# Gate and up products of an expert taken in turn, chunk by chunk

## The chip, the cores and the metric

The kernel runs on one core of a Trainium2 chip. The metric is the device time of one execution in microseconds; less is better. The engines of the core run side by side, each through its own instruction stream: PE (TensorE) multiplies matrices, ACT (ScalarE) and DVE (VectorE) do elementwise work, POOL (GpSimd) does the indirect transfers, SP (SyncE) issues the plain ones. They wait for each other through semaphores. "ACTq" and the like in a trace is an engine's sequencer: register loads, branches and the issue of DMAs.

## What is computed

A transformer block over 8 x 512 tokens of width 1024: cross attention, then a mixture of experts. The change touches the second part alone. Cut to that:

```
x2d = layernorm(x).reshape(4096, 1024)
weights, experts = top_k(softmax(x2d @ gate_kernel), 8)      # 8 of 32 experts a token, weights made to sum to 1
for each expert e, rows of its tokens sorted together:
    w0 = rows @ gate_proj[e]                                 # 1024 -> 384
    w1 = rows @ up_proj[e]                                   # 1024 -> 384
    expert_out = (silu(w0) * w1) @ down_proj[e]              # 384 -> 1024
x = x + the expert outputs, weighted and summed for each token
```

All of it is float32. A product is made of three matmuls on parts of its operands: each operand is split into a high part (the value rounded to the matmul's type) and a low part (what the rounding left), and hi x hi, hi x lo and lo x hi are added up in PSUM.

## The kernel before

Four stages follow each other: `compress`, `attend`, `project_and_route` and `run_experts`. The change lies in the last.

`run_experts` walks over tiles of 128 token slots; each tile belongs to one expert, and the tiles of an expert follow each other. This input makes 272 tiles, so 8 or 9 for an expert on average, and 31 times a tile is the last of its expert. Every engine runs its own loop over the tiles, four unrolled to a trip. In one step t:

- PE runs `multiply_in(t)`, the gate and the up product, and then `multiply_out(t-1)`, the down product of the tile before. The tokens, transposed (`xT`, hi and lo, 8 chunks of 128 features), are the stationary operand; the weights move, 384 columns for gate and up, 512 for down. Gate is 8 chunks x 3 matmuls, up as many, down 2 halves x 3 chunks x 3 = 18: 66 matmuls a tile. The gate accumulates in one PSUM bank, up in another, down in two more.
- ACT makes silu of the gate product as soon as it is complete (`g_ok`), issues the four small DMAs that fetch the token numbers of the tile four steps on (`fetch_tokens`), and when the up product is complete too (`u_ok`) takes the high part of the next tile's tokens (`turn(t+1)`, two ACTIVATEs). `xT` exists once, so this can't start while up still reads it. Further on it evacuates a half of the down product and takes the high part of h.
- DVE transposes the gathered tokens of the next tile into `turned`, multiplies silu by the up product (`inner`), takes the low part of the next tokens (`turn`), transposes `inner` into h in 16 small instructions (`turn_inner`), evacuates the other half of the down product and takes the low part of h.
- POOL gathers tokens two tiles ahead and adds results into the output.
- SP loads an expert's weights in six pieces of 768 KB into raw buffers, each as soon as the low part of the same piece of the expert before has been taken.

The weights' hi and lo parts exist once as well. After the last tile of an expert they are overwritten piece by piece: ACT copies the raw piece (high part), DVE subtracts (low part). This is `split`; it runs under a branch on a number from the tile table (`now`), and is skipped in the other steps. Pieces 0 and 1 are the halves of the gate weights, 2 and 3 those of the up weights, 4 and 5 of the down weights. Where the pieces stand in a step:

```
act.activation(silu[:], g_ps[:, 0:M], ACT.Silu).then_inc(silu_ok, 1)
split(*now, t, (0, 1))                       # L1540: gate pieces, while PE multiplies up
    fetch_tokens(*later(k, i, AHEAD))        # L1543
    act.wait_ge(u_ok, t + 1)
    turn(t + 1)
    split(*now, t, (2, 3))                   # L1547: up pieces
```

PE waits for the next tokens' low parts (`x_lo`) before `multiply_in`, and for the two gate pieces (`w_lo`) before the gate product and the two up pieces before the up product. Semaphores alone set the order between engines; within an engine it is the order of the code.

Of the kernel before, what the change touches and what calls it, by code (L numbers as in the profile page):

```python
# [16 lines left out]
P = 128  # L17
# [11 lines left out]
DC = D // P  # L29
# [15 lines left out]
E, TOPK, M = 32, 8, 384  # L45
# [1273 lines left out]
def run_experts(nc, W_g, W_u, W_d, ident_in, quarter_in, x1n, table, tile_table, out):  # L1319
    PIECES, IN, OUT = 6, 4, 2  # L1320
    PIECE = DC * M // 2
    UP, DOWN = DC * M, 2 * DC * M
    W = DOWN + MC * D
    FIRST = 2
    AHEAD = 4
    with ExitStack() as ctx:
# [5 lines left out]
        w = [mem.sb(f"w_{s}", [P, W], F32R) for s in HI_LO]  # L1332
# [3 lines left out]
        rows = [mem.sb(f"rows{i}", [P, QUARTERS], I32) for i in range(UNROLL)]  # L1336
# [13 lines left out]
        w_hi, w_lo = mem.sem("w_hi"), mem.sem("w_lo")  # L1350
# [6 lines left out]
        g_ok, u_ok, silu_ok, inner_ok = (mem.sem(n) for n in ("g_ok", "u_ok", "silu_ok", "inner_ok"))  # L1357
# [36 lines left out]
        def first(k, i, n=1):  # L1394

            return isinstance(k, int) and at(k, i) < n
# [9 lines left out]
        @block.sync  # L1406
        def _(sp):
            sp.dma_start(ident[:], ident_in).then_inc(tiles_in, 16)
            sp.dma_start(quarter[:], quarter_in, allow_slow_non_contiguous=True).then_inc(tiles_in, 16)
            sp.dma_start(tiles[:], tile_table[0:TILES, :].rearrange("(a t) c -> a (t c)", a=1)).then_inc(tiles_in, 16)  # L1410

            def piece(e, q):

                if q < 4:
                    rows = slice(q % 2 * DC // 2, (q % 2 + 1) * DC // 2)
                    return (W_g, W_u)[q // 2][e].rearrange("(c p) n -> p c n", p=P)[:, rows, :]
                return W_d[e].rearrange("(c p) n -> p c n", p=P)[:, :, (q - 4) * BANK:(q - 3) * BANK]

            def load(e, q):
                src = piece(e, q)  # L1420
                sp.dma_start(raw[q][:].rearrange("p (c n) -> p c n", n=src.shape[2]), src).then_inc(raw_in[q], 16)

            def wait_split(e, q):

                if q < IN:
                    sp.wait_ge(w_lo, e * IN + q + 1)
                else:
                    sp.wait_ge(down_lo, e * OUT + q - IN + 1)

            for q in range(PIECES):  # L1430
                if q == FIRST:
                    sp.wait_ge(x_in[0], QUARTERS * 16)
                load(0, q)
            with sp.Fori(0, E - 1) as e:
                after = sp.snap(e + 1)
                for q in range(PIECES):
                    wait_split(e, q)
                    sp.sem_inc(carry, 1)
                    load(after, q)
# [47 lines left out]
        def _(act):  # L1487
# [47 lines left out]
            def step(k, i, final):  # L1535
                t = at(k, i)
                now = following(act, k, i)
                act.wait_ge(g_ok, t + 1)
                act.activation(silu[:], g_ps[:, 0:M], ACT.Silu).then_inc(silu_ok, 1)
                split(*now, t, (0, 1))  # L1540
                if there(i, AHEAD, final):
                    act.wait_ge(rows_ok, t + AHEAD - 1)
                    fetch_tokens(*later(k, i, AHEAD))  # L1543
                if there(i, 1, final):
                    act.wait_ge(u_ok, t + 1)
                    turn(t + 1)
                    split(*now, t, (2, 3))  # L1547
                if not first(k, i):
                    result(*earlier(k, i), t - 1)
                    split(*following(act, *earlier(k, i)), t - 1, (4, 5))  # L1550
                act.wait_ge(h_ok, t + 1)
                if not first(k, i):
                    act.wait_ge(y_ok, t * 2)
                act.activation(hT[0][:], h[:], ACT.Copy).then_inc(h_hi, 1)  # L1554
# [5 lines left out]
        def _(pe):  # L1560
# [3 lines left out]
            def multiply_in(k, i):  # L1564
                t = at(k, i)
                e = number(pe, k, i, 1, E - 1)
                pe.wait_ge(x_lo, t * 2 + 2)
                for m, (ps, start, ok, read) in enumerate(((g_ps, 0, g_ok, silu_ok), (u_ps, UP, u_ok, inner_ok))):
                    if not first(k, i):
                        pe.wait_ge(w_lo, e * IN + m * 2 + 2)  # L1570
                        pe.wait_ge(read, t)
                    for c in range(DC):
                        if first(k, i) and c % 4 == 0:
                            pe.wait_ge(w_lo, m * 2 + c // 4 + 1)
                        mm = split_product(pe, ps[:, 0:M], [a[:, c, :] for a in xT],
                                           [a[:, start + c * M:start + (c + 1) * M] for a in w], c == 0, c == DC - 1)
                    mm.then_inc(ok, 1)

            def multiply_out(k, i):
                t = at(k, i)  # L1580
# [21 lines left out]
        def _(dve):  # L1602
# [68 lines left out]
            def step(k, i, final):  # L1671
# [3 lines left out]
                    transpose(*later(k, i, 1))  # L1675
                if there(i, AHEAD - 1, final):
                    find_rows(*later(k, i, AHEAD - 1))
                split(*now, (0, 1))
                dve.wait_ge(silu_ok, t + 1)
                dve.wait_ge(u_ok, t + 1)  # L1680
                dve.tensor_tensor(inner[:], silu[:], u_ps[:, 0:M], ALU.mult).then_inc(inner_ok, 1)  # L1681
                if there(i, 1, final):
                    turn(t + 1)
                    split(*now, (2, 3))
                turn_inner(t)
                if not first(k, i):
                    result(*earlier(k, i), t - 1)
# [70 lines left out]
```

## Time and profile before

| | before |
|---|---|
| median of 3 runs | 6701.85 us (6701.78 to 6704.06) |
| profiled execution | 6701.34 us |
| its span, first to last instruction | 6699.7 us |
| granted TensorE clock, mean | 0.990 |
| PE busy | 6490.4 us (97%) |
| DVE busy | 4641.7 us (69%) |
| ACT busy | 2601.3 us (39%) |
| POOL busy | 2129.9 us (32%) |
| expert stage, first gate matmul to the last down matmul | 3190.3 to 6685 us |

Times within a trace count from the start of the span. An engine's busy time is the union of its instructions; a matmul's end is modelled, and consecutive matmuls overlap, so their pace is read from one start to the next and not from their durations. "Idle before" is the time in which an engine did nothing before an instruction, with the instruction whose semaphore ended it; for PE, where the modelled end of the last matmul reaches past the next regular start, it shows somewhat less than what is lost.

### The profile page before, as it was taken

To read this page: it belongs to the slowest core of one execution; us is meant where nothing else is said; L and a number is where in the kernel's file an instruction comes from. 1 tells how busy PE (TensorE), PEld (TensorE's weight loads), DVE (VectorE), ACT (ScalarE), POOL (GpSimd) and SP (SyncE) were. 2 spreads that over 40 slices of the span, in tenths; PEclk is the share of its full clock that TensorE was granted. 3 is DMA by queue.
4 is the path that set the end of the run, shared out by engine and by line. 5 is a ranking of instruction groups with operands and counts; after the bars stand their busy time and mean duration, and the time that the engine had idled before them with its cause. 6 is when DMAs were issued, how large, how long until landed. Compare 5 with 4: busy or idle time off the path is not lost.

```text
span 6699.7 us, 119466 instructions
## 1 busy us (share of the span) xinstructions
PE 6490.4 (97%) x32812; PEld 5723.5 (85%) x32813; DVE 4641.7 (69%) x10991; ACT 2601.3 (39%) x4522; POOL 2129.9 (32%) x1999
## 2 busy tenths in 40 slices
PE   7989999999999899997999999999999999999998
PEld 6768888888888788886899999999999999999998
DVE  5657777777777644433777777777778777777776
ACT  3456666666666522221223232222223223332322
POOL 0010000100100023333455555555555555555554
PEclk9999999999999999998999999999999999999999
DMA  6442221222122243332555554555555555554553
GB/s 212 181 162 98 82 89 70 81 96 85 61 83 82 69 143 110 105 102 77 142 119 127 121 138 110 128 121 112 128 121 138 129 120 131 138 142 113 129 121 74
DMA packets 526343, 768.84 MB, mean 115 GB/s; under 512 B 217024, under 2 KB 352321, under 8 KB 526146
## 3 DMA queue, kind: packets, MB, share of 16 engines
q1 hardware_dynamic: 253218, 473.89, 20.7%
q0 software_dynamic: 110016, 292.17, 19.9%
q10 hardware_dynamic: 163040, 1.95, 1.6%
q8 instruction: 33, 0.54, 0.0%
q14 instruction: 36, 0.29, 0.0%
HBM read 527.10 MB, written 250.09 MB: 116 GB/s over the span
## 4 chain that ended last, share of the span: by engine, by line
PE 37%; DVE 8%; issue 4%; ACTq 2%; DVEq 2%; ACT 1%; DMA 0%; POOL 0%; SPq 0%; POOLq 0%
PE d_yps L60 4%; PE d_gate L61 4%; PE d_gate L60 4%; PE d_gate L62 4%; PE d_yps L62 4%; PE d_yps L61 4%; DVE d_h L1642 4%; PE d_up L61 4%; PE d_up L60 4%; PE d_up L62 4%; DVE d_w_lo L67 2%; DVEq L1400 1%; DVE d_xT_lo L67 1%; ACTq L1506 1%; ACTq L1400 1%
## 5 line engine op out<-in xcount | busy, mean ns | idle before, releaser
L1455 POOL DMA_INDIRECT d_x<-x1n,d_rows x1088 | 1168.5, 1074 | 357.6 <-issue 347.4
L1642 DVE STREAM_TRANSPOSE d_h<-d_inner 32x96 f32<-32x96 f32 x4352 | 1171.8, 269 | 54.5
L1465 POOL DMA_INDIRECT out_rows<-d_y,d_slots x272 | 460.1, 1692 | 1354.4 <-issue 981.1
L60 PE MATMUL d_gate<-d_w_hi,d_xT_hi 128*128 128x384 f32 x2176 | 739.3, 340 | 64.9 <-DVE d_xT_lo L67 64.4
L61 PE MATMUL d_gate<-d_w_lo,d_xT_hi 128*128 128x384 f32 x2176 | 737.6, 339 | 0.0
L61 PE MATMUL d_up<-d_w_lo,d_xT_hi 128*128 128x384 f32 x2176 | 736.1, 338 | 0.0
L62 PE MATMUL d_gate<-d_w_hi,d_xT_lo 128*128 128x384 f32 x2176 | 736.1, 338 | 0.0
L60 PE MATMUL d_up<-d_w_hi,d_xT_hi 128*128 128x384 f32 x2176 | 734.8, 338 | 0.0
L62 PE MATMUL d_up<-d_w_hi,d_xT_lo 128*128 128x384 f32 x2176 | 734.3, 337 | 0.0
L60 PE MATMUL d_yps<-d_w_hi,d_hT_hi 128*128 128x512 f32 x1632 | 647.6, 397 | 14.3 <-DVE d_hT_lo L67 13.2
L1514 ACT ACTIVATE d_xT_hi<-d_turned 128x512 fp32r<-128x512 f32 x544 | 313.8, 624 | 883.6 <-PE d_up L62 676.6
L61 PE MATMUL d_yps<-d_w_lo,d_hT_hi 128*128 128x512 f32 x1632 | 643.7, 394 | 0.0
L62 PE MATMUL d_yps<-d_w_hi,d_hT_lo 128*128 128x512 f32 x1632 | 643.7, 394 | 0.0
L1629 DVE STREAM_TRANSPOSE d_turned<-d_x 128x1024 f32<-128x1024 f32 x272 | 338.6, 1245 | 307.8 <-issue 277.7
L1554 ACT ACTIVATE d_hT_hi<-d_h 128x384 fp32r<-128x384 f32 x272 | 143.0, 526 | 1043.1 <-DVE d_h L1642 1043.1
L778 ACT ACTIVATE b_probs<-b_probs,b_nmax 128x512 f32<-128x512 f32 x512 | 371.0, 725 | 369.5 <-DVE b_nmax L847 367.6
L60 PEld LDWEIGHTS d_gate<-d_w_hi,d_xT_hi 128*128 128x128 f32 x2176 | 409.9, 188 | 88.9 <-DVE d_xT_lo L67 41.7
L847 DVE CUSTOM_DVE_ANT_0 b_probs<-b_scores,b_mask 128x512 f32<-128x512 f32 x512 | 350.7, 685 | 127.5 <-PE b_scores L693 124.7
L1681 DVE TENSOR_TENSOR d_inner<-d_silu,d_up 128x384 f32<-128x384 f32 x272 | 150.1, 552 | 410.7 <-PE d_up L62 410.7
L60 PE MATMUL c_acc<-c_wo_hi,c_oT_hi 128*128 128x512 f32 x1024 | 405.2, 396 | 22.3 <-DVE c_wo_lo L67 22.0
L1085 POOL DMA_INDIRECT table<-c_entry,c_slot x256 | 247.7, 967 | 552.3 <-DVE c_slot L1284 476.6
L61 PEld LDWEIGHTS d_gate<-d_w_lo,d_xT_hi 128*128 128x128 f32 x2176 | 410.0, 188 | 10.1
(238 smaller groups left out, 14834.6 us busy)
## 6 DMA issues: line engine op xcount, KB each, us to landing
d_raw<-in_L_ffn_gate_proj SPq DMA_DIRECT2D x64, 768.0 KB, 6.2
d_raw<-in_L_ffn_up_proj SPq DMA_DIRECT2D x64, 768.0 KB, 6.8
d_raw<-in_L_ffn_down_proj SPq DMA_DIRECT2D x64, 768.0 KB
outT<-b_out SPq DMA_DIRECT2D x129, 256.0 KB, 2.0
c_raw<-outT SPq DMA_DIRECT2D x124, 256.0 KB, 5.0
b_qc_hi<-qcT_hi SPq DMA_DIRECT2D x32, 768.0 KB, 4.3
b_qc_lo<-qcT_lo SPq DMA_DIRECT2D x32, 768.0 KB, 5.8
d_tokens<-table ACTq DMA_DIRECT2D x1088, 0.5 KB
```

The costliest lines, as they stand in the source:

```text
L60: pe.matmul(out, lhsT_hi, rhs_hi, start=start, stop=False)
L61: pe.matmul(out, lhsT_hi, rhs_lo, start=False, stop=False)
L62: return pe.matmul(out, lhsT_lo, rhs_hi, start=False, stop=stop)
L67: return dve.tensor_tensor(lo, whole, hi.bitcast(F32), ALU.subtract)
L778: act.activation(probs[i][:, t, :], probs[i][:, t, :], ACT.Exp, bias=nmax[:, i, t:t + 1], scale=-1.0, accum_out=rsum[:, i, t:t + 1]).then_ ...
L847: dve.tensor_tensor_reduce(probs[i][:, t, :], s_ps[t % SB][:], mask[odd][:, t, :], -SCALE, 3e38, ALU.add, ALU.min, nmax[:, i, t:t + 1]).th ...
L1085: pool.indirect_dma_start(table, bass.IndirectOffsetOnAxis(slot[i % 2][:, k:k + 1].bitcast(U32), 0), entry[i % 2][:, k, :], None).then_inc ...
L1455: pool.indirect_dma_start(xg[i % 2][:, n, :], None, x1n.rearrange("t (a d) -> (t a) d", a=QUARTERS), bass.IndirectOffsetOnAxis(rows[i][:, ...
L1465: pool.indirect_dma_start(out, bass.IndirectOffsetOnAxis(slots[i][:, 0:1].bitcast(U32), 0), y[i % 2][:], None, compute_op=ALU.add).then_in ...
L1514: act.activation(xT[0][:, half, :], turned[:, half, :], ACT.Copy).then_inc(x_hi, 1)
L1629: dve.transpose(turned[:].rearrange("p c (n q) -> p c n q", q=BLOCK), xg[i % 2][:].rearrange("p n (c j) -> p c n j", j=BLOCK)).then_inc(x_ ...
L1642: last = dve.transpose(h[j * BLOCK:(j + 1) * BLOCK, :, a * BLOCK:(a + 1) * BLOCK], inner[a * BLOCK:(a + 1) * BLOCK, :] .rearrange("p (c q) ...
```

## The change

On PE the two loops are exchanged: the outer one goes over the 8 chunks, the inner one over gate and up. Chunk c of gate is followed by chunk c of up. The piece of weights that holds a chunk changes with it: piece 0 is now the first half of gate, piece 1 the first half of up, 2 and 3 the second halves. PE waits for pieces 0 and 1 before chunk 0 and for pieces 2 and 3 before chunk 4, and for the readers of both banks before chunk 0. On ACT and DVE the `split` of pieces 0 and 1 moves behind `turn(t+1)`, next to that of 2 and 3. Sizes, counts of matmuls, buffers and transfers stay.

```
             def piece(e, q):
                 if q < 4:
-                    rows = slice(q % 2 * DC // 2, (q % 2 + 1) * DC // 2)
-                    return (W_g, W_u)[q // 2][e].rearrange("(c p) n -> p c n", p=P)[:, rows, :]
+                    rows = slice(q // 2 * DC // 2, (q // 2 + 1) * DC // 2)
+                    return (W_g, W_u)[q % 2][e].rearrange("(c p) n -> p c n", p=P)[:, rows, :]
...
                 act.activation(silu[:], g_ps[:, 0:M], ACT.Silu).then_inc(silu_ok, 1)
-                split(*now, t, (0, 1))
                 if there(i, AHEAD, final):
                     act.wait_ge(rows_ok, t + AHEAD - 1)
                     fetch_tokens(*later(k, i, AHEAD))
                 if there(i, 1, final):
                     act.wait_ge(u_ok, t + 1)
                     turn(t + 1)
-                    split(*now, t, (2, 3))
+                    split(*now, t, (0, 1, 2, 3))
...
                 pe.wait_ge(x_lo, t * 2 + 2)
-                for m, (ps, start, ok, read) in enumerate(((g_ps, 0, g_ok, silu_ok), (u_ps, UP, u_ok, inner_ok))):
-                    if not first(k, i):
-                        pe.wait_ge(w_lo, e * IN + m * 2 + 2)
-                        pe.wait_ge(read, t)
-                    for c in range(DC):
-                        if first(k, i) and c % 4 == 0:
-                            pe.wait_ge(w_lo, m * 2 + c // 4 + 1)
+                parts = ((g_ps, g_ok), (u_ps, u_ok))
+                if not first(k, i):
+                    pe.wait_ge(silu_ok, t)
+                    pe.wait_ge(inner_ok, t)
+                for c in range(DC):
+                    if c % 4 == 0:
+                        pe.wait_ge(w_lo, e * IN + 2 + c // 4 * 2)
+                    for m, (ps, ok) in enumerate(parts):
+                        start = (c // 4 * 2 + m) * PIECE + c % 4 * M
                         mm = split_product(pe, ps[:, 0:M], [a[:, c, :] for a in xT],
-                                           [a[:, start + c * M:start + (c + 1) * M] for a in w], c == 0, c == DC - 1)
-                    mm.then_inc(ok, 1)
+                                           [a[:, start:start + M] for a in w], c == 0, c == DC - 1)
+                        if c == DC - 1:
+                            mm.then_inc(ok, 1)
...
-                split(*now, (0, 1))
                 dve.wait_ge(silu_ok, t + 1)
                 dve.wait_ge(u_ok, t + 1)
                 dve.tensor_tensor(inner[:], silu[:], u_ps[:, 0:M], ALU.mult).then_inc(inner_ok, 1)
                 if there(i, 1, final):
                     turn(t + 1)
-                    split(*now, (2, 3))
+                    split(*now, (0, 1, 2, 3))
```

How instructions move, first on ACT in one step of the loop: before, from silu to the pieces of the up weights. `d_raw0` to `d_raw3` are the raw pieces, `d_tokens` the token numbers.

```order
L1539 ACTIVATE d_silu<-d_gate 128x384 [waits d_g_ok]
L1492 COMPARE_AND_BRANCH
L1494 ISA
L1497 ACTIVATE d_w_hi<-d_raw 128x1536 [waits d_raw0_in]
L1497 ACTIVATE d_w_hi<-d_raw 128x1536 [waits d_raw1_in]
...
L1506 DMA d_tokens<-table 32x4x1 x4
L1514 ACTIVATE d_xT_hi<-d_turned 128x512 [waits d_x_turned,d_u_ok]
L1514 ACTIVATE d_xT_hi<-d_turned 128x512
...
L1497 ACTIVATE d_w_hi<-d_raw 128x1536 [waits d_raw2_in]
L1497 ACTIVATE d_w_hi<-d_raw 128x1536 [waits d_raw3_in]
```

The same step of the changed kernel on ACT:

```order
L1539 ACTIVATE d_silu<-d_gate 128x384 [waits d_g_ok]
...
L1506 DMA d_tokens<-table 32x4x1 x4
L1514 ACTIVATE d_xT_hi<-d_turned 128x512 [waits d_x_turned,d_u_ok]
L1514 ACTIVATE d_xT_hi<-d_turned 128x512
L1492 COMPARE_AND_BRANCH
L1494 ISA
L1497 ACTIVATE d_w_hi<-d_raw 128x1536 [waits d_raw0_in]
L1497 ACTIVATE d_w_hi<-d_raw 128x1536 [waits d_raw1_in]
L1497 ACTIVATE d_w_hi<-d_raw 128x1536 [waits d_raw2_in]
L1497 ACTIVATE d_w_hi<-d_raw 128x1536 [waits d_raw3_in]
```

The first two pieces went behind the tokens' high part, and one branch is gone; silu and the four DMAs still stand ahead of the tokens' high part, in the same order as before.

The end of `multiply_in` on PE before, from the last gate matmuls over the first of up:

```order
L60 MATMUL d_gate<-d_w_hi,d_xT_hi 128x384
L61 MATMUL d_gate<-d_w_lo,d_xT_hi 128x384
L62 MATMUL d_gate<-d_w_hi,d_xT_lo 128x384
...
L60 MATMUL d_up<-d_w_hi,d_xT_hi 128x384 [waits d_inner_ok,d_w_lo]
L61 MATMUL d_up<-d_w_lo,d_xT_hi 128x384
L62 MATMUL d_up<-d_w_hi,d_xT_lo 128x384
```

And the last six matmuls of the two products in the changed kernel:

```order
L60 MATMUL d_gate<-d_w_hi,d_xT_hi 128x384
L61 MATMUL d_gate<-d_w_lo,d_xT_hi 128x384
L62 MATMUL d_gate<-d_w_hi,d_xT_lo 128x384
L60 MATMUL d_up<-d_w_hi,d_xT_hi 128x384
L61 MATMUL d_up<-d_w_lo,d_xT_hi 128x384
L62 MATMUL d_up<-d_w_hi,d_xT_lo 128x384
```

Before, 24 matmuls of up followed the last one of gate; now three do, and the wait for the reader of the up bank has moved to the start of the two products.

## Rows read from the trace of the kernel before

**Rows 1.** Page: busy us, share of span, instructions of each engine.

```profile
PE 6490.4 (97%) x32812; PEld 5723.5 (85%) x32813; DVE 4641.7 (69%) x10991; ACT 2601.3 (39%) x4522; POOL 2129.9 (32%) x1999
```

**Rows 2.** Waits of PE from 3185 us on: us in total, times, longest.

```profile
PE d_gate L60 <- DVE d_xT_lo L67: 64.4, 33, 41.6
PE d_yps L60 <- DVE d_hT_lo L67: 13.2, 34, 2.5
```

**Rows 3.** Timeline of PE, a plain tile: start us, duration us, instruction.

```profile
5004.86 0.34 PE L62 MATMUL d_gate<-d_w_hi,d_xT_lo 128*128 128x384 f32 x1
5005.04 0.34 PE L60 MATMUL d_up<-d_w_hi,d_xT_hi 128*128 128x384 f32 x1
...
5009.09 0.34 PE L62 MATMUL d_up<-d_w_hi,d_xT_lo 128*128 128x384 f32 x1
5009.26 0.39 PE L60 MATMUL d_yps<-d_w_hi,d_hT_hi 128*128 128x512 f32 x1
...
5013.44 0.34 PE L60 MATMUL d_gate<-d_w_hi,d_xT_hi 128*128 128x384 f32 x1
```

**Rows 4.** Timeline of ACT, the same plain tile; in brackets idle before and releaser.

```profile
5005.24 0.49 ACT L1539 ACTIVATE d_silu<-d_gate 128x384 f32<-128x384 f32 x1 [1.31 <-PE d_gate L62]
5006.24 2.06 ACTq L1506 DMA_DIRECT2D d_tokens<-table  x4
5009.46 1.15 ACT L1514 ACTIVATE d_xT_hi<-d_turned 128x512 fp32r<-128x512 f32 x2 [3.73 <-PE d_up L62]
```

**Rows 5.** Line L1492, 5004 to 5006 us: count, duration ns min/median/max, start.

```profile
L1492 ACTq COMPARE_BRANCH  x1: 45/45/45, 5005.2 to 5005.2; - x1
```

**Rows 6.** Timeline of ACT, first tile of a new expert.

```profile
4699.53 0.53 ACT L1554 ACTIVATE d_hT_hi<-d_h 128x384 fp32r<-128x384 f32 x1 [6.71 <-DVE d_h L1642]
4700.79 0.49 ACT L1539 ACTIVATE d_silu<-d_gate 128x384 f32<-128x384 f32 x1 [0.74 <-issue]
4701.81 1.77 ACTq L1506 DMA_DIRECT2D d_tokens<-table  x4
4703.69 1.15 ACT L1514 ACTIVATE d_xT_hi<-d_turned 128x512 fp32r<-128x512 f32 x2 [2.40 <-DVE d_rows L1622]
```

**Rows 7.** Timeline of PE, the gate product after that tile.

```profile
4705.89 0.41 PE L60 MATMUL d_gate<-d_w_hi,d_xT_hi 128*128 128x384 f32 x1 [0.52 <-DVE d_xT_lo L67]
```

**Rows 8.** Timeline of ACT, last tile of an expert and the next.

```profile
4825.83 0.81 ACTq L1506 DMA_DIRECT2D d_tokens<-table  x2
4826.37 1.48 ACT L1497 ACTIVATE d_w_hi<-d_raw 128x1536 fp32r<-128x1536 f32 x1
...
4828.83 1.15 ACT L1514 ACTIVATE d_xT_hi<-d_turned 128x512 fp32r<-128x512 f32 x2 [0.98 <-PE d_up L62]
4829.89 2.85 ACT L1497 ACTIVATE d_w_hi<-d_raw 128x1536 fp32r<-128x1536 f32 x2
...
4839.48 0.53 ACT L1554 ACTIVATE d_hT_hi<-d_h 128x384 fp32r<-128x384 f32 x1 [6.17 <-DVE d_h L1642]
4841.51 0.49 ACT L1539 ACTIVATE d_silu<-d_gate 128x384 f32<-128x384 f32 x1 [1.50 <-issue]
```

**Rows 9.** Timeline of DVE, the same stretch.

```profile
4831.52 3.42 DVE L67 TENSOR_TENSOR d_w_lo<-d_raw,d_w_hi 128x1536 fp32r<-128x1536 f32 x2
...
4840.06 0.55 DVE L67 TENSOR_TENSOR d_hT_lo<-d_h,d_hT_hi 128x384 fp32r<-128x384 f32 x1
```

**Rows 10.** Tile d_w_hi on ACT: count, ns min/median/max, first and last start.

```profile
L1497 ACT ACTIVATE d_w_hi<-d_raw x186: 1464/1476/1495, 3315.9 to 6552.3; 128x1536 fp32r<-128x1536 f32 x186
```

**Rows 11.** Windows: us, busy us of PE, PEld, DVE, ACT, POOL, PEclk, DMA, GB/s.

```profile
47.90:51.30 3.40, 3.40 (x17) 3.40 (x17) 1.38 (x2) 1.78 (x3) 0.00 (x0) 0.50 0.90 360
3205.20:3212.00 6.80, 3.69 (x12) 3.72 (x13) 5.53 (x19) 1.15 (x2) 5.28 (x7) 0.50 1.05 362
```

**Rows 12.** Timelines of PE: the matmuls after two idle stretches.

```profile
47.86 0.90 PE L308 MATMUL a_tp<-a_ident,a_ctx_raw 128*128 128x128 f32 x3 [3.43 <-DMA a_ctx_raw<-in_ctx]
...
3208.31 0.66 PE L60 MATMUL d_gate<-d_w_hi,d_xT_hi 128*128 128x384 f32 x1 [7.23 <-DVE d_xT_lo L67]
```

More of the change, by code:

```diff
@@ L1321, in run_experts @@
     PIECE = DC * M // 2
-    UP, DOWN = DC * M, 2 * DC * M
+    DOWN = 2 * DC * M
     W = DOWN + MC * D
```

## The prediction

> **What bounds the kernel now.** I read the page's busy shares first: PE is at work 97% of the span, DVE 69%, ACT 39% [rows 1]. So the question is what PE would wait for, and the list of its waits in the expert stage says how little that is: 64.4 us on the tokens' low parts, of which 41.6 are the start of the stage, and 13.2 us on h [rows 2]. Then I followed one plain tile on PE. Matmuls of gate and up start 0.175 us apart; the step from the gate bank to the up bank takes no longer (5004.86 to 5005.04). Those of the down product are 0.232 apart. From the last up matmul (5009.09) to the first gate matmul of the next tile it is 4.35 us: one pitch and 18 matmuls, with no gap [rows 3]. That stretch, the down product of the tile before, is all the time there is to take the next tokens' parts, because their buffer is read until the last up matmul. Last I read ACT in the same tile: silu starts 0.38 us after the start of the last gate matmul, four DMAs are issued from 1.00 us after that (2.06 us), and only then does ACT reach its wait for up; the tokens' high part starts as soon as up is complete [rows 4]. All of silu and of the issues lies beside the up product.
>
> **The change part by part.** I count from T, the start of the last up matmul of a tile.
>
> *The plain tile.* Before, silu started 24 pitches ahead of up's end. Now three matmuls stand between the last one of gate and the last one of up, 3 x 0.175 = 0.53 us, so silu starts at T - 0.53 + 0.38 = T - 0.15. Silu itself still ends before up is complete, so `inner` on DVE isn't late. But the four issues stand behind silu and ahead of the tokens' high part on ACT, and they lose their cover. What the chain from silu to the next gate matmul takes when nothing else holds it is shown by the first tile of a new expert, where silu is late: silu 4700.79, issues 4701.81 for 1.77, high part 4703.69, which is 0.11 after the last issue though up had been complete for long [rows 6], gate 4705.89 [rows 7]: 5.10 us. One skipped branch drops out between silu and the issues. The row gives it 0.05 us [rows 5]; with the gap behind it I take 0.15, at most the 0.51 from silu's end to the first issue [rows 4]. So the next gate matmul starts at T - 0.15 + 4.95 = T + 4.80 in place of T + 4.35: 0.45 us of PE lost in a tile. The issues took 1.77 us there and 2.06 in the plain tile; in the changed kernel they run at the same place of the tile as in [rows 6], beside the down product, so I take the shorter, and 0.74 us is the upper end. 267 of the 271 steps have it (the first is bound by the start, the last three issue nothing): 267 x 0.45 = 120 us, up to 198.
>
> The Trainium skill, Advanced Engine Details and Errata, section Sequencer Loop, says that while a control instruction runs in microcode, other engine instructions can be read and queued. If the issues were of that kind, the high part would not wait for them and these 120 us would be nothing. The 0.11 us between the last issue and the high part [rows 6] speaks against it; it is the first rival.
>
> *The last tile of an expert.* 186 piece copies on ACT are 31 changes of expert with six pieces each [rows 10]. Before, pieces 0 and 1 were split while PE did the up product, and 2 and 3 during the down product. Now all four come after the tokens' parts. The high part of the tokens starts 2.90 us after silu [rows 6], less 0.15: T + 2.60. The first piece's copy starts 1.06 us behind that and takes 1.48 [rows 8]: it ends at T + 5.14. Its low part on DVE takes 1.75, the next one ends 1.67 later, as two take 3.42 [rows 9]: T + 6.92 and T + 8.59. PE needs both before chunk 0, and with 0.25 us from the semaphore to the matmul (4703.69 to 4705.89, less copy and two low parts) it starts at T + 8.84. Against the plain T + 4.80 that is 4.04 us more. Pieces 2 and 3 are ready at T + 11.93; chunk 4 comes at T + 8.84 + 24 x 0.175 = T + 13.04 and doesn't wait.
>
> What is late next: h of this tile stands behind the four low parts on DVE. ACT's copy of h came 4.54 us after the end of the last low part (4834.94 to 4839.48) [rows 8, 9], so at T + 16.47, and the next silu 1.26 to 2.03 us after it [rows 6, 8]: T + 17.73 to 18.50. Without that it would start at T + 8.84 + 47 x 0.175 - 0.15 = T + 16.92. So the second tile's tokens are 0.8 to 1.6 us late; I take 1.0, as the long case is one of the four unrolled steps. Its h and the down pieces keep DVE behind for one more tile: 0.35, between 0 and 1.0. Together 4.04 + 1.0 + 0.35 = 5.4 us, 31 times: 167 us, between 125 and 200.
>
> *What goes.* The stalls before at these places: 64.4 - 41.6 - 7.2 (first tile [rows 12]) = 15.6 us, and 13.2 - 2.5 = 10.7 us on h [rows 2]; each is shown 0.16 us short, as a matmul's modelled end is 0.34 after its start and the pitch 0.175 [rows 3]. With 31 and 33 times that makes 20.6 + 16.0 = 37 us, all of which the sums above contain anew.
>
> *The clock.* PE idles some 4.3 us at each change of expert now. In this trace an idle stretch of 3.43 us was followed by 3.4 us at a granted clock of 0.50, the 1.2 GHz level, and one of 7.23 us by another, in which 3.7 us of work lay [rows 11, 12]; the stalls at changes so far (0.52 in [rows 7]) lie at 1.00. So I expect a half clock behind the long stall. It costs 1.7 us of work, but the product then ends later than h is ready, so that the second tile's 1.0 us shrinks; I take 0.8 us net, 31 x 0.8 = 25 us, between 0 and 53.
>
> *Nothing from the rest.* The weights' pieces keep size and count; SP loads a raw piece when its low part is done, and it is needed an expert, 8.5 tiles on average, later. The new wait on both banks' readers is met: silu and `inner` are done by T + 1, the next product starts at T + 4.80, and only PE's own next product is queued behind it. Matmuls keep their count. That two sums are open in alternating banks isn't shown by any row; the bank change at 5005.04 cost nothing [rows 3]. By the pitches 0.175 at 384 columns and 0.232 at 512, 4 ns of a matmul are not columns, so 13056 matmuls (272 x 48) could give or take 55 us at most; I take 0.
>
> The Trainium skill, TensorE: Matmul & The Clock Gate, section A second HAM failure mode, tells of a kernel that went round PSUM banks, idled a little between groups of matmuls and swung between the two clocks. That would be a rival of its own, below; the short stalls at 1.00 [rows 7] speak against it.
>
> **Sum.** 6701.3 (profiled execution; the median of the runs is 0.5 higher, which changes nothing) + 120 + 167 - 37 + 25 = 6976 us, 4.1% slower. The ends: 120 + 125 - 37 = 208 gives 6909; 198 + 200 - 37 + 53 = 414 gives 7115.
>
> **The rivals.** *The issues don't hold ACT.* Then the plain tile loses nothing, the tokens' high part starts at up's end (T + 0.37), the pieces are ready at T + 6.4, and a change costs 2.25 + 0.6 on h + 0.9 later = 3.7 us: 115 - 37 = 78, 6780 us. For it: in a split a copy did start while issues went on (4825.83 and 4826.37 in [rows 8]). Against: that copy stands ahead of the issues in the order, the tokens' high part behind them, and the 0.11 us above. 0.08.
>
> *The clock swings in plain tiles too*, since each has a gap now. A half-clock stretch of 3.4 us a tile loses 1.7 us: 6976 + 267 x 1.7 = 7430. For: both idle stretches of [rows 12] had a half-clock one behind them; against: the gap of a plain tile is far shorter than either, and nearer to the 0.52 us in [rows 7], which had none. 0.04.
>
> *Faster: alternating banks shorten the pitch.* A matmul is shown 0.34 us long and starts every 0.175, so two overlap; if adding twice in a row into one bank holds the pitch, each third matmul now is freed of it. It has to give 275 / 13056 = 21 ns a matmul to decide; at 30 ns the time is 6976 - 392 = 6584. Against it: the change of bank at 5005.04 is no faster, and 4 ns are all that isn't columns. 0.03.
>
> **How the numbers follow.** The forecast has 0.83, the rivals 0.08, 0.04 and 0.03, and 0.02 is left for sums that cancel to within 0.2%, about what this kernel's measurement can tell from no change. Range 6885 to 7095: the forecast's own ends, the lower moved down a little towards the first rival, the upper cut where all bounds would have to be at their worst. Faster 0.03, same 0.02, slower 0.95.
>
> **What would show it.** PE should wait for the tokens' low parts in nearly every tile, by 0.3 us as the trace counts it, with the high part on ACT right behind the fourth issue. The first gate matmul after a change should wait for `d_w_lo`, some 4.3 us, with a granted clock of 0.50 behind it. The pitch should stay 0.175. I'd be wrong if the high part starts before the issues end, if the second pieces are waited for at chunk 4, or if the pitch moves.

## The result and the profile after

The changed kernel takes 7141.9 us, the median of four runs (7140.6 to 7144.4), against 6702.5 us before: 1.0656 times as long, 95% interval 1.0639 to 1.0672. The forecast was 6976 us with a range to 7095. The direction was right, the size was not: 439 us were lost where 275 were expected.

The page of the changed kernel (first its span, then the busy time of each engine, its share and instructions) shows the same instructions as [rows 1], and PE at 93% in place of 97%:

```profile
span 7139.0 us, 118559 instructions
PE 6619.8 (93%) x32812; PEld 5775.4 (81%) x32813; DVE 4641.6 (65%) x10991; ACT 2577.3 (36%) x4522; POOL 2107.6 (30%) x1999
```

So the span didn't grow by more work. The page shows 310 us more of idle time on PE; its busy time is 129 us longer with the same matmuls, as those behind a stall run slower and the last one ahead of a stall is counted up to its modelled end. The waits of PE from 3185 us on (total, times, longest), which answer to [rows 2]:

```profile
PE d_gate L60 <- DVE d_xT_lo L67: 221.8, 235, 41.7
PE d_gate L60 <- DVE d_w_lo L67: 150.6, 32, 4.9
PE d_yps L60 <- DVE d_hT_lo L67: 15.4, 32, 2.5
```

Both waits that the prediction named are there: the tokens' low parts in 234 tiles beside the start of the stage (41.7 us, as before), and the weights' low parts at each change of expert. The third row is close to what it was (13.2 us).

**A plain tile.** The timeline of PE, with the last matmul of the up product (T = 3441.80), the last of the down product, and the first two of the next tile:

```profile
3441.80 0.34 PE L62 MATMUL d_up<-d_w_hi,d_xT_lo 128*128 128x384 f32 x1
...
3445.92 0.40 PE L62 MATMUL d_yps<-d_w_hi,d_hT_lo 128*128 128x512 f32 x1
3447.19 0.44 PE L60 MATMUL d_gate<-d_w_hi,d_xT_hi 128*128 128x384 f32 x1 [0.87 <-DVE d_xT_lo L67]
3447.47 0.34 PE L61 MATMUL d_gate<-d_w_lo,d_xT_hi 128*128 128x384 f32 x1
```

The next tile starts at T + 5.39 us; in [rows 3] it was T + 4.35. That is 1.04 us lost where the prediction had 0.45. The second matmul follows after 0.28 and not 0.175 us: each restart loses another 0.1. ACT in the same tile, answering to [rows 4]:

```profile
3441.65 0.49 ACT L1539 ACTIVATE d_silu<-d_gate 128x384 f32<-128x384 f32 x1 [3.28 <-PE d_gate L62]
3443.16 1.83 ACTq L1506 DMA_DIRECT2D d_tokens<-table  x4
3445.10 1.16 ACT L1514 ACTIVATE d_xT_hi<-d_turned 128x512 fp32r<-128x512 f32 x2 [2.96 <-issue]
```

Silu starts at T - 0.15, the issues take 1.83 us, and the high part starts 0.11 us behind the last one: all three as forecast. But from silu to the first issue it is 1.51 us; in [rows 4] and [rows 6] it was 1.00 and 1.02. The chain of waits (start us, us, what) has what lies between:

```profile
3441.73 0.06 ACTq L1400
3441.82 0.95 ACTq L1400
3442.80 0.15 ACTq L1400
...
3443.16 0.32 ACTq L1506
```

Line 1400 is `number`, which loads a number of the tile table into a register of ACT ahead of the four issues; the table lies in the core's on-chip memory (SBUF, `d_tiles`). This load took 0.95 us. The same line around the issues of this tile, then in the plain tile of [rows 4] of the kernel before, then from 3340 to 6600 us of the kernel before (count, ns min/median/max, first and last start):

```profile
L1400 ACTq TENSOR_LOAD <-d_tiles x1: 949/949/949, 3441.8 to 3441.8; - x1
```

```profile
L1400 ACTq TENSOR_LOAD <-d_tiles x1: 285/285/285, 5005.6 to 5005.6; - x1
...
L1400 ACTq TENSOR_LOAD <-d_tiles x1274: 271/277/1159, 3341.1 to 6599.8; - x182
```

The instruction is unchanged. It took 0.285 us in the plain tile of [rows 4], and 0.281 in the tile of [rows 6], where it began at 4701.1, just ahead of POOL's scatter-add (4701.22). The maximum of 1159 ns stood in the trace of before: there 34 of ACT's loads in the stage took over 0.4 us, about one at each change of expert. Now it is 209, and 204 of them stand ahead of the four issues, in three tiles of four.

What differs is the scatter-add of a tile's results by POOL (line 1465). Timeline of POOL, first of the changed kernel, then of the tile of [rows 4]:

```profile
3439.54 1.62 POOL L1465 DMA_INDIRECT out_rows<-d_y,d_slots  x1 [6.01 <-issue]
```

```profile
5005.09 1.63 POOL L1465 DMA_INDIRECT out_rows<-d_y,d_slots  x1 [4.76 <-issue]
```

The first packets of the scatter-add moved 2.2 us after the start of POOL's issue in both kernels. Before, the load at 5005.6 ran while POOL was still issuing, ahead of them. Now silu, and with it the load, comes late enough in the tile to start 0.66 us after POOL's issue has ended (3441.16), which is 2.28 us after its start, amid the scatter's transfers. ACT's loads from 3340 to 6600 us of the changed kernel, sorted by the time from the end of the last such issue (us; count, mean and longest):

```
after that end    loads   mean   longest
0.0 to 0.5         27     0.28   0.29
0.5 to 1.0        172     0.95   0.99
2.0 to 3.0         19     0.35   0.66
3.0 and later     912     0.28   0.29
```

Busy DMA engines alone don't do it. Windows of the changed kernel (us, busy us of PE, PEld, DVE, ACT, POOL, PEclk, DMA share, GB/s): the first holds the slow load, the second another load of that line, whose row stands under it.

```profile
3441.70:3442.80 1.10, 1.10 (x7) 0.97 (x6) 0.56 (x1) 0.44 (x1) 0.80 (x2) 1.00 1.26 112
3500.30:3500.80 0.50, 0.50 (x5) 0.50 (x4) 0.50 (x1) 0.50 (x1) 0.00 (x0) 1.00 1.06 399
...
L1400 ACTq TENSOR_LOAD <-d_tiles x1: 274/274/274, 3500.4 to 3500.4; - x1
```

With 399 GB/s moving, mostly weights, the load takes 0.274 us; with 112 GB/s and the scatter-add under way, 0.949.

So the rate in GB/s is not what sets it. The Trainium skill, DMA: Bandwidth & Descriptors, section Latency and other measured facts, gives a floor of some 600 ns for `tensor_load`. The trace does not agree: the median of ACT's loads is 277 ns here, and the measurement decides.

**A change of expert.** Timelines of ACT, DVE and PE, last tile of an expert (T = 3483.10), answering to [rows 8, 9] and [rows 7]:

```profile
3482.94 0.49 ACT L1539 ACTIVATE d_silu<-d_gate 128x384 f32<-128x384 f32 x1 [3.29 <-PE d_gate L62]
3484.48 1.84 ACTq L1506 DMA_DIRECT2D d_tokens<-table  x4
3486.44 1.15 ACT L1514 ACTIVATE d_xT_hi<-d_turned 128x512 fp32r<-128x512 f32 x2 [3.01 <-issue]
3487.50 5.59 ACT L1497 ACTIVATE d_w_hi<-d_raw 128x1536 fp32r<-128x1536 f32 x4
...
3489.00 6.76 DVE L67 TENSOR_TENSOR d_w_lo<-d_raw,d_w_hi 128x1536 fp32r<-128x1536 f32 x4 [0.60 <-ACT d_w_hi L1497]
...
3483.10 0.34 PE L62 MATMUL d_up<-d_w_hi,d_xT_lo 128*128 128x384 f32 x1
...
3492.48 0.69 PE L60 MATMUL d_gate<-d_w_hi,d_xT_hi 128*128 128x384 f32 x1 [4.84 <-DVE d_w_lo L67]
3493.29 0.52 PE L62 MATMUL d_gate<-d_w_hi,d_xT_lo 128*128 128x384 f32 x1
```

PE starts at T + 9.38 (forecast T + 8.84). The tokens' high part was due at T + 2.60 and came at T + 3.34, so the slow load explains the difference and more; what follows the high part took 0.2 us less than it was given. The windows around that stall show the clock (columns as above):

```profile
3487.50:3490.10 2.60, 0.13 (x1) 0.00 (x0) 2.00 (x3) 2.60 (x3) 1.12 (x1) 0.99 0.34 101
3490.10:3496.90 6.80, 4.42 (x14) 4.42 (x15) 6.75 (x9) 3.56 (x4) 0.00 (x0) 0.50 0.71 196
3496.90:3501.00 4.10, 4.10 (x25) 4.10 (x24) 3.92 (x14) 0.53 (x1) 0.00 (x0) 1.00 1.05 366
```

The 1.2 GHz level holds for 6.8 us, of which PE works 4.42, and it does so at each of the 31 changes; [rows 11] had such stretches of 3.4 and 6.8 us.

**Where the 439 us are.** To book them I took the time from each matmul's start to the next in the expert stage and counted what was above the regular pitch (0.1755 us in gate and up, 0.2325 in the down product). Sums over the stage, in us:

```
                                        before    after    forecast
173 plain tiles                            2.9    198.7        78
31 first tiles of an expert, the stall    -0.1    154.5       139
  slow matmuls behind it                   1.7     74.5        25
  wait for h                               3.8      0.0         0
31 second tiles                           41.3     41.2        45
third tiles                                0.7     19.4        25
start and end of the stage                15.0     17.1         -
all                                       65.2    505.5       312
```

The forecast's column puts its 0.45 us of a plain tile into each kind: 4.04 + 0.45 in a first tile, 1.0 + 0.45 in a second, 0.35 + 0.45 in a third; the 25 of the clock are net of what it gives back elsewhere; and 37 us of stalls go, which leaves 275. Two rows are far off: the plain tiles by 121 us, and the slow matmuls by 50, where a gross figure stands against a net one (by the run below that keeps PE at work, the net miss is 15).

### The profile page after: what moved, and what is told of

It reads as the page before. It is cut to its first block, busy times and chain, and to the rows that moved or that the text cites. A ratio compares the mean times of both kernels' runs of the same rounds, so it can differ in the third digit from the quotient of the medians.

```text
span 7139.0 us, 118559 instructions
## 1 busy us (share of the span) xinstructions
PE 6619.8 (93%) x32812; PEld 5775.4 (81%) x32813; DVE 4641.6 (65%) x10991; ACT 2577.3 (36%) x4522; POOL 2107.6 (30%) x1999
## 4 chain that ended last, share of the span: by engine, by line
PE 31%; ACTq 11%; issue 5%; DVE 4%; ACT 3%; DMA 1%; DVEq 0%; POOL 0%; SPq 0%; POOLq 0%
ACTq L1506 7%; PE d_gate L60 6%; PE d_gate L62 5%; PE d_gate L61 5%; PE d_up L60 5%; PE d_up L62 5%; PE d_up L61 5%; ACTq L1400 4%; DVE d_xT_lo L67 2%; ACT d_xT_hi L1514 2%; DVE d_w_lo L67 1%; DMA out_rows<-d_y,d_slots 1%; ACT d_w_hi L1497 1%; DVE d_h L1644 1%; DVEq L1609 0%
## 5 line engine op out<-in xcount | busy, mean ns | idle before, releaser
L1455 POOL DMA_INDIRECT d_x<-x1n,d_rows x1088 | 1146.1, 1053 | 357.4 <-issue 347.2
L60 PE MATMUL d_gate<-d_w_hi,d_xT_hi 128*128 128x384 f32 x2176 | 782.7, 360 | 372.6 <-DVE d_xT_lo L67 221.8
L67 DVE TENSOR_TENSOR d_xT_lo<-d_turned,d_xT_hi 128x512 fp32r<-128x512 f32 x544 | 352.4, 690 | 733.7 <-ACT d_xT_hi L1514 730.4
L61 PE MATMUL d_gate<-d_w_lo,d_xT_hi 128*128 128x384 f32 x2176 | 753.0, 346 | 0.0
L62 PE MATMUL d_gate<-d_w_hi,d_xT_lo 128*128 128x384 f32 x2176 | 751.9, 346 | 0.0
L60 PE MATMUL d_up<-d_w_hi,d_xT_hi 128*128 128x384 f32 x2176 | 750.1, 345 | 0.0
L1539 ACT ACTIVATE d_silu<-d_gate 128x384 f32<-128x384 f32 x272 | 133.7, 491 | 860.8 <-PE d_gate L62 856.4
```

The lines of the kernel that those rows point to most:

```text
L60: pe.matmul(out, lhsT_hi, rhs_hi, start=start, stop=False)
L61: pe.matmul(out, lhsT_hi, rhs_lo, start=False, stop=False)
L62: return pe.matmul(out, lhsT_lo, rhs_hi, start=False, stop=stop)
L67: return dve.tensor_tensor(lo, whole, hi.bitcast(F32), ALU.subtract)
L1455: pool.indirect_dma_start(xg[i % 2][:, n, :], None, x1n.rearrange("t (a d) -> (t a) d", a=QUARTERS), bass.IndirectOffsetOnAxis(rows[i][:, ...
```

## The experiments

The theory: three parts of ACT's order cost the time. (a) The issues stand ahead of the tokens' parts on ACT and lost their cover when silu became late; (b) the register load ahead of them became slow because of the scatter-add; (c) four pieces of the next weights came behind the up product, with the half clock behind the stall. The rivals: the alternation itself costs something on PE (banks, pitch); the load is slow for the gathers' traffic, or because it stands where it stands on ACT.

### The issues behind the tokens' parts

Two kernels take `fetch_tokens`, the load and the four issues, out of the chain: the changed one, and the one before as a comparison (its last context line is `split(*now, t, (2, 3))`).

```
-                if there(i, AHEAD, final):
-                    act.wait_ge(rows_ok, t + AHEAD - 1)
-                    fetch_tokens(*later(k, i, AHEAD))
                 if there(i, 1, final):
                     act.wait_ge(u_ok, t + 1)
                     turn(t + 1)
                     split(*now, t, (0, 1, 2, 3))
+                if there(i, AHEAD, final):
+                    act.wait_ge(rows_ok, t + AHEAD - 1)
+                    fetch_tokens(*later(k, i, AHEAD))
```

> The changed kernel with fetch_tokens (register load and four DMA issues on ACT) moved behind the tokens' high part and the four pieces. If load and issues on ACT are what PE waits for in plain tiles, the high part starts at the end of up, the plain tile has no gap, pieces 0 and 1 are ready about 6.4 us after the last up matmul, PE stalls 2.2 us at a change of expert and keeps its clock: about 6770 us. If the alternation itself (banks, order of chunks, waits for both readers) makes the plain tile longer, it stays above 7000 us.

> The kernel before with fetch_tokens moved behind the tokens' high part and the up pieces. If the stalls of the second tile of each expert (20.7 us in 31) come from the register load and issues between a late silu and the tokens' high part, they go: about 6681 us. If they come from the late silu itself, nothing changes: 6702 us.

The changed kernel with this edit took 6773.7 us, 1.0104 times the kernel before (1.0087 to 1.0121): 368 of the 439 us are gone. Its ACT in a plain tile, and PE's waits:

```profile
3439.22 0.49 ACT L1539 ACTIVATE d_silu<-d_gate 128x384 f32<-128x384 f32 x1 [5.08 <-PE d_gate L62]
3439.74 1.16 ACT L1514 ACTIVATE d_xT_hi<-d_turned 128x512 fp32r<-128x512 f32 x2
3440.74 1.77 ACTq L1506 DMA_DIRECT2D d_tokens<-table  x4
...
PE d_gate L60 <- DVE d_w_lo L67: 61.0, 32, 2.0
PE d_gate L60 <- DVE d_xT_lo L67: 47.0, 2, 41.7
```

The high part follows silu with nothing between, and plain tiles wait no more. The stall at a change falls from 5.0 to 2.1 us by the pitch count, and what is left of the loss is (c). In the kernel before, the same edit gave 6682.4 us, 0.9971 (0.9959 to 0.9982): there the issues held up second tiles alone, 21 us of PE's time, of which 17 went. So (a) and (b) together are worth 368 in the changed kernel and 20 in the one before.

### The table number read ahead of the wait for gate

```
-                start = number(act, k, i, 0, SLOTS)
+                if start is None:
+                    start = number(act, k, i, 0, SLOTS)
...
+                start = number(act, *later(k, i, AHEAD), 0, SLOTS) if there(i, AHEAD, final) else None
                 act.wait_ge(g_ok, t + 1)
```

> The changed kernel with the register load of fetch_tokens alone read ahead of the wait for gate; the four issues stay ahead of the tokens' high part. If the load (0.95 us in the changed kernel's plain tiles, 0.28 before) is a large part of the gap, issues follow silu at once, the high part starts 2.0 us after the last up matmul, and plain tiles have no gap; changes of expert still stall 3.9 us with a half clock behind: about 6875 us. If the four issues set the gap, it shrinks by no more than the 0.6 us by which the load grew: about 7020 us.

6866.9 us, 1.0242 (1.0225 to 1.0259). The four issues stay where the change put them; only the load left the path.

```profile
PE d_gate L60 <- DVE d_w_lo L67: 114.0, 32, 3.7
PE d_gate L60 <- DVE d_xT_lo L67: 54.1, 19, 41.9
```

Plain tiles lose 0.3 us more than before in all 173 together. So the issues alone, 1.96 us a tile here, just fit beside the down product; it was the load, with the operations around it, that put the chain past its end. Taking it out is worth 275 us of the 439, some 1.0 us in each of 267 tiles, where the forecast's rows had 0.28 for it.

### The scatter-add earlier, and none

The first of these moves DVE's work on the down product ahead of its transposes of h, so that POOL's scatter-add comes 4.5 us earlier; the second takes the scatter-add away, in the changed kernel both.

```
-                turn_inner(t)
                 if not first(k, i):
                     result(*earlier(k, i), t - 1)
+                turn_inner(t)
+                if not first(k, i):
                     split(*following(dve, *earlier(k, i)), (4, 5))
```

> The changed kernel with DVE's evacuation of the down product moved ahead of the 16 transposes of h, so that the scatter-add of the results starts some 4.5 us earlier in the tile; all work stays. If ACT's register load is slow because it falls into the first microseconds of the scatter-add, it takes 0.28 us again and the plain gap shrinks from 1.03 to 0.45 us: about 7020 us. If it is slow because of its place behind silu at the start of the tile, nothing changes: 7142 us.

```
-                pool.sem_inc(carry, 1)
-                pool.indirect_dma_start(out, bass.IndirectOffsetOnAxis(slots[i][:, 0:1].bitcast(U32), 0),
-                                        y[i % 2][:], None, compute_op=ALU.add).then_inc(added, 16)
+                pool.sem_inc(added, 16)
```

> The changed kernel without the scatter-add of the results into the output (left out; its semaphore is set by hand), so that no transfer of it runs at any time. If the scatter-add slows ACT's register load, the load takes 0.28 us and the plain gap is 0.45 us, as in the run that moves the scatter-add: about 7020 us. If other traffic (the gather of tokens, the weights) or the place in the tile slows it: 7142 us.

Without the scatter-add it is 6951.6 us, 1.0372 (1.0355 to 1.0389), some 70 less than I expected: the plain tiles give back 122 us and the tiles around a change another 61. All loads of ACT in that stage, and PE's waits:

```profile
L1400 ACTq TENSOR_LOAD <-d_tiles x1185: 272/277/296, 3340.5 to 6597.9; - x198
...
PE d_gate L60 <- DVE d_w_lo L67: 128.8, 32, 4.1
PE d_gate L60 <- DVE d_xT_lo L67: 66.1, 97, 41.8
```

No load is above 0.296 us, though the gathers of tokens and the loads of weights go on. That clears them: the scatter-add makes the load slow. The four issues take 1.77 us at the median here and 1.84 at most; in the changed kernel it is 1.84, and up to 2.99. A plain tile loses 0.32 us to the stall and 0.12 to the restart, 0.44 together, where the forecast had 0.45. The whole, 6951.6, is 24 us from the forecast, but not term by term: the slow matmuls cost 61 us in place of 25, and the second and third tiles 35 in place of 70.

With the scatter-add earlier it is 7021.1 us, 1.0475 (1.0457 to 1.0492), as expected in sum. ACT's load in the plain tile is back to 0.28 us (silu to first issue 0.85), and the plain tile's stall to 0.31. But the sum is right partly by another's loss:

```profile
L1400 DVEq TENSOR_LOAD <-d_tiles x934: 297/326/1320, 3340.4 to 6599.7; - x187
...
PE d_gate L60 <- DVE d_w_lo L67: 128.0, 32, 4.1
PE d_gate L60 <- DVE d_xT_lo L67: 72.3, 96, 41.5
PE d_yps L60 <- DVE d_hT_lo L67: 60.1, 37, 6.8
```

DVE's loads, never above 0.32 us in the changed kernel, now run amid the scatter-add and reach 1.32; second tiles wait 56 us for h in place of 18. The slow load in the chain of PE went from one engine to the other with the scatter-add. (ACT still has 209 loads over 0.4 us, but they no longer stand ahead of its issues.)

### Writing in place of adding

```
-                                        y[i % 2][:], None, compute_op=ALU.add).then_inc(added, 16)
+                                        y[i % 2][:], None).then_inc(added, 16)
```

> The changed kernel with the scatter of the results writing in place of adding (the sum over a token's experts is left out); bytes read from the core's memory and the moment stay. If ACT's register load waits because the transfer reads the results out of the core's memory, it stays at 0.95 us and the time at about 7142 us. If it waits because of the adding (which reads the output rows as well), the load takes 0.28 us, as without any scatter, and the time is about 6955 us.

7050.9 us, 1.0517 (1.05 to 1.0535): neither of the two values expected but the middle between them. POOL's issue and ACT's load in a plain tile:

```profile
3437.13 0.99 POOL L1465 DMA_INDIRECT out_rows<-d_y,d_slots  x1 [6.02 <-issue]
...
L1400 ACTq TENSOR_LOAD <-d_tiles x1: 544/544/544, 3439.4 to 3439.4; - x1
```

The load begins 2.3 us after the start of POOL's issue, as in the changed kernel, and takes 0.54 us and not 0.95; a plain tile's stall is 0.58. So scattered writes slow a load by themselves, and adding slows it more. The adding isn't the only difference, though: POOL's issue is shorter (0.99 us, 1.62 there), and in this tile the packets of the scatter moved from 1.6 to 2.8 us after its start, where those of the scatter-add began at 2.2 and still moved at 4. The load met the end of the one and the beginning of the other; 28 loads that began earlier, 1.5 to 2.0 us after the start of the issue, took 1.39 (up to 1.65). What part of the adding makes the difference stays open.

### The pieces late, without the alternation

In the kernel before, with its order gate then up, all four pieces go behind the tokens' parts on ACT and on DVE:

```
-                split(*now, t, (0, 1))
...
-                    split(*now, t, (2, 3))
+                    split(*now, t, (0, 1, 2, 3))
```

> One part alone: the kernel before (gate, then up; pieces numbered as before), with the four pieces of a new expert split behind the tokens' high part as in the changed kernel. Silu and the issues keep their cover by the up product. If the move of the pieces and the loss of cover for silu and issues are two separate costs, plain tiles have no gap here and only the changes of expert pay, as in the run with late issues (6774 us) but with issues on the second tile's chain: about 6795 us. If the alternation itself cost something beside these two, this run comes out clearly below 6774 us.

6790.0 us, 1.013 (1.0113 to 1.0147). The products don't alternate, silu is early, plain tiles lose nothing, and a change of expert stalls 2.1 us with 28 us of slow matmuls in all: the same as in the changed kernel with its issues moved back (65 and 28 us in both). So (c) is a matter of where the pieces are split.

### The alternation, with pieces and issues out of the way

PE signals once more after chunk 3 of the alternating product; pieces 0 and 1, which hold chunks 0 to 3 of both, are then split while chunks 4 to 7 run, and the issues go behind the tokens' parts.

```
+                        if q == 0:
+                            act.wait_ge(g_ok, t * 2 + 1)
...
-                act.wait_ge(g_ok, t + 1)
+                split(*now, t, (0, 1))
+                act.wait_ge(g_ok, t * 2 + 2)
...
-                    split(*now, t, (0, 1, 2, 3))
+                    split(*now, t, (2, 3))
...
+                    if c == DC // 2 - 1:
+                        mm.then_inc(g_ok, 1)
```

> The alternation kept, its two costs taken away: PE signals after chunk 3, so that pieces 0 and 1 (which chunks 0 to 3 use) are split while chunks 4 to 7 run, and fetch_tokens stands behind the tokens' high part and pieces 2 and 3. If alternation as such costs nothing, this is as fast as the kernel before with late issues: about 6681 us, below both kernels. If two open sums in alternating banks or the order of chunks cost something, it stays above 6702 us.

6678.3 us, 0.9963 (0.9949 to 0.9977): as fast as the kernel before with its issues moved (6682.4; the two intervals overlap), and faster than both kernels of the change. PE's waits:

```profile
PE d_gate L60 <- DVE d_xT_lo L67: 47.2, 5, 41.6
PE d_gate L60 <- DVE d_w_lo L67: 1.1, 1, 1.1
```

Nothing is left of the 439 us with every product alternating. Within the interval of some 10 us to either side, the banks and the order of the matmuls cost nothing and give nothing; that rival and the forecast's rival of a shorter pitch both fall. From the changed kernel with late issues to this one it is 95 us: that is (c), clock and all.

### PE kept at work through the stall

28 transposes of the identity into a spare bank stand ahead of the alternating product and its waits, at each change of expert alone; the branch for them stands in every tile, and the plain tiles lose as much as without it.

```
+                    with pe.If(due > 0):
+                        for _ in range(28):
+                            pe.transpose(spare[:, 0:P], ident[:], ident[:])
```

> The changed kernel with 28 transposes of the identity into a spare bank on PE at each change of expert, ahead of the wait for the next tokens, some 4 us of work in the place of idling; nothing else is changed. In the changed kernel the first product after a change takes 2.4 us more than 48 pitches, 31 times 75 us. If that is the half clock behind the idle stretch, the granted clock stays at 1.00 there and most of it goes, less what the second tile loses again on h: about 7080 us. If the slow matmuls come from the splits that run beside them, nothing changes: 7142 us.

7102.1 us, 1.0596 (1.0578 to 1.0613), 40 us under the changed kernel where I expected 62. Windows around the first change, then two of PE's waits:

```profile
3333.40:3338.30 4.90, 3.23 (x29) 2.98 (x27) 4.30 (x5) 4.90 (x5) 1.10 (x1) 1.00 0.22 62
3338.30:3347.40 9.10, 8.72 (x48) 8.39 (x48) 8.79 (x21) 1.78 (x3) 0.00 (x0) 1.00 0.95 334
...
PE d_gate L60 <- DVE d_w_lo L67: 55.6, 32, 1.8
PE d_yps L60 <- DVE d_hT_lo L67: 30.1, 61, 2.6
```

The product behind the stall runs at 2.4 GHz (at 29 of the 31 changes), and its slow matmuls fall from 75 to 7 us. (The wait for the pieces is shown shorter since the transposes lie in it; by the pitch count the stall is still 5.0 us.) But h is late next, as the forecast had it: the first tile's down product now waits 19 us for it, where it waited nothing. The half clock costs 40 us net, 1.3 a change.

## Why the prediction failed

**The step that failed is the plain tile's chain from silu to the next gate matmul.** I put 4.95 us, copied from [rows 6]; it took 5.54 in the tile shown, and with the restart a plain tile lost 1.15 us and not 0.45. The piece of the chain that was mis-sized is the one from silu to the first issue: 0.87 us was taken (1.02 less the skipped branch), and 1.51 came. In it lies the register load, which the forecast doesn't name. I took the whole piece as fixed, as [rows 4] and [rows 6] show it, with a load of 0.28 us in both. But the load took 0.95 us, as the change moves it against another engine's transfers: from 0.5 us behind the start of the scatter's issue (5005.6) to 2.3 us behind it (3441.82). The upper end, 0.74 us a tile, came from issues and not from the load, so the range missed it too. The run without the scatter-add shows it: with the load at 0.28 us the plain tile loses 0.44, and silu to first issue takes 0.85. The slow load is worth the difference of 190 us to the changed kernel (the scatter-add's own traffic goes with it).

**The half clock** was a smaller miss: I reckoned with the first window of [rows 11], 3.4 us at the lower level and 1.7 us of PE's time, 0.8 net (25 us in all, up to 53). It was 6.8 us, as in that group's second window, which follows a longer stall, and 2.4 of PE's time; the run with PE kept at work gives 40 us net, 1.3 a change.

**What held.** The issues hold ACT: the high part starts 0.11 us behind the last one in the plain tile and 0.12 in the last tile of an expert, so the first rival fell. The Trainium skill, Advanced Engine Details and Errata, section Sequencer Loop, has it that other engine instructions can be read and queued while a control instruction runs; the trace shows no gain from that at these issues, as the engine instruction behind the four started 0.11 us after the last. Silu came at T - 0.15. The pieces cost 155 - 31 x 1.03 = 123 us over the plain stall, 4.0 a change, where 4.04 was forecast. (In that working T + 5.14 + 1.75 is T + 6.89 and not 6.92, which is 1 us in all.) Pieces 2 and 3 were not waited for. The pitch stayed 0.175, and the clock 1.00 outside the stalls at changes, so the plain tiles' gaps of 1 us didn't bring the clock down and the rival at 7430 us fell.

**Steps that came out by luck.** [Rows 6] gave the issues 1.77 us, and I chose that over the 2.06 of [rows 4], arguing by their place beside the down product; 1.83 came. But the issues follow the scatter-add too: without it none took over 1.84, with it up to 2.99 in the changed kernel. What had to be asked, of the issues and of the load, was where they stand against POOL's transfers, and in the tiles of [rows 4] and [rows 6] the load ran ahead of them. The second tiles lose 41 us (45 forecast), but of that only 17 is the wait for the tokens that was to make up all of it, and 18 is a wait for h. The third tiles lose 19 us (25 forecast), but 0.6 without the scatter-add: the slow load stood in for a delay that didn't come.

## What to carry to other kernels

When a change delays a chain by a few microseconds, list what other engines start in that new place: a register load that reads memory isn't a fixed cost, and the largest duration of its line, with what ran beside it, is the bound to take. On an engine that runs its instructions in order, what only serves later tiles (issues, table reads) belongs behind the work that the next product waits for, or ahead of the wait, where it costs nothing. Then the order of the matmuls is free: here both orders give the same time once the issues and half of the pieces are out of the way.

## What the runs showed of the hardware

- A register load from SBUF takes 0.277 us at the median on ACT and 0.302 on DVE. Beside a scatter-add (128 rows, 512 KB) it took 0.95 us on ACT when it began 0.5 to 1.0 us after the end of POOL's issue (172 loads of the changed kernel), 1.12 at 1.0 to 1.5 us (25 loads of the kernel before), and up to 1.32 on DVE. 399 GB/s of other traffic leave it at 0.274. A scatter that only writes slows it too: 0.54 us (175 loads) and 1.39 (28).
- Four DMA issues on ACT take 1.77 us without the scatter-add (1.84 at most), 1.84 at the median and up to 2.99 with it, and the engine instruction behind them starts 0.1 us after the last.
- After a stall of 1 us or of 0.3 us alike, the first matmuls lose another 0.12 us at full clock (20.9 and 20.8 us in 173 tiles, where tiles without a stall show 0.02 each).
- The granted clock was 0.50 for 6.8 us around the end of the stall, 4.84 us as the trace shows it, at every one of the 31 changes, and slow matmuls cost 2.1 to 2.7 us there. Behind the stalls of 2.1 us in the two kernels with late pieces it is one or the other: 1.6 to 1.7 us at 16 changes, 0.1 at the other 15.
- Two sums open in two banks, alternating every three matmuls, run at the same pitch as one at a time: 0.175 us.
